# Moving one product per unit from VectorE to POOL in the rounds of a two-layer sequence kernel, with the sum behind it a slot later

**Profile.** How to read it: one execution, slowest core, us unless ns; L and a number is a source line. 1 busy time by engine, 2 the same in 40 slices (tenths; PEclk the granted TensorE clock), 3 DMA queues, 4 the chain that set the end, 5 groups by cost and what they waited for, 6 DMA issues and landing times. The chain is left out here.

```text
span 733.1 us, 6246 instructions
## 1 busy us (share of the span) xinstructions
PE 556.6 (76%) x1994; PEld 389.8 (53%) x1994; DVE 556.2 (76%) x658; ACT 422.6 (58%) x558; POOL 258.3 (35%) x190
## 2 busy tenths in 40 slices
PE   4889888705665566664579997784989997799998
PEld 1343334303544444443357686552778865578886
DVE  6999999849999999987547989648787896431112
ACT  6245254389999999967336875336468644411110
POOL 3985765600000000000055976255488554200000
PEclk9999999956788888887689999787899999999999
DMA  8000000012211111110130110012401012130001
GB/s 287 2 1 1 29 29 1 37 42 63 74 43 43 44 43 43 44 43 0 56 117 15 30 44 29 14 44 93 152 29 44 15 30 71 59 114 1 1 0 59
DMA packets 17969, 34.54 MB, mean 47 GB/s; under 512 B 2640, under 2 KB 2768, under 8 KB 17936
## 3 DMA queue, kind: packets, MB, share of 16 engines
q1 hardware_dynamic: 17936, 34.14, 14.3%
HBM read 25.74 MB, written 8.39 MB: 47 GB/s over the span
## 5 line engine op out<-in xcount | busy, mean ns | idle before, releaser
L1379 DVE TENSOR_TENSOR ps_u<-act_h,ps_u 128x512 f32<-128x512 f32 x33 | 22.8, 692 | 82.4 <-PE ps_u L1288 75.7
L270 POOL TENSOR_TENSOR xl<-base,xh 128x512 fp32r<-128x512 f32 x3 | 4.2, 1434 | 221.6 <-ACT xh L264 221.6
L1087 ACT ACT_TABLE_LOAD x54 | 69.3, 1283 | 8.1 <-PEq L760 7.1
L1127 ACT ACTIVATE hh<-ps_u 128x512 fp32r<-128x512 f32 x33 | 19.7, 597 | 93.4 <-DVE ps_u L1379 93.4
L1288 PE MATMUL ps_g<-xh,wh 128*128 128x512 f32 x108 | 46.7, 432 | 24.1 <-DVE xl L1472 15.5
L175 PE MATMUL ps_u<-xh,wh 128*128 128x512 f32 x36 | 23.4, 650 | 48.0 <-DVE wl L882 48.0
L891 DVE COPY_PREDICATED even_leaves<-bits_pair,odd_leaves 128x3072 f32<-128x3072 uint8 x13 | 46.5, 3578 | 12.3 <-ACT even_leaves L812 12.3
L1133 ACT ACTIVATE act_h<-ps_g 128x512 f32<-128x512 f32 x33 | 19.7, 598 | 59.1 <-PE ps_g L1288 58.9
L1288 PE MATMUL ps_g<-xh,wl 128*128 128x512 f32 x108 | 46.0, 425 | 0.0
L1288 PE MATMUL ps_g<-xl,wh 128*128 128x512 f32 x108 | 45.6, 422 | 0.0
L1288 PE MATMUL ps_u<-xh,wh 128*128 128x512 f32 x108 | 44.4, 411 | 0.8 <-DVE hl L1385 0.7
(11 more groups left out here) (292 smaller groups left out, 1766.4 us busy)
## 6 DMA issues: line engine op xcount, KB each, us to landing
idx_pair<-in_idx SPq DMA_DIRECT2D x15, 384.0 KB, 3.0
kb<-in_k SPq DMA_DIRECT2D x16, 256.0 KB, 2.7
idx_sb<-in_idx SPq DMA_DIRECT2D x7, 384.0 KB, 3.1
kb_first<-in_k SPq DMA_DIRECT2D x8, 256.0 KB, 4.6
xb_first<-in_x SPq DMA_DIRECT2D x8, 256.0 KB, 4.8
base_rounds<-in_x SPq DMA_DIRECT2D x8, 256.0 KB, 4.8
xs_rounds<-in_x SPq DMA_DIRECT2D x8, 256.0 KB, 2.9
x_scratch<-base_rounds SPq DMA_DIRECT2D x8, 256.0 KB, 2.0
```

The source lines that it names most:

```text
L270: of.tensor_tensor(self.v["xl"][:, c, :], self.v["base1"][:, c, :], self.v["xh"][:, c, :].bitcast(F32), ALU.subtract).then_inc(self.S["x_l ...
L1087: nc.scalar.preload_act_table_set(name)
L1127: nc.scalar.activation(hh[j % 2][:, :], ps_u[:, :], ACT.Copy).then_inc(S["h_hi"], 1)
L1379: V.tensor_tensor(ps_u[:, :], act_h, ps_u[:, :], ALU.mult).then_inc(S["h_full"], 1)
```

**Old kernel.**

- median of 3 runs: 734.77 us (734.12 to 736.57)
- the profiled execution's own time: 734.86 us
- span of its trace: 733.1 us
- busy TensorE, VectorE, ScalarE, POOL: 556.6, 556.2, 422.6, 258.3 us
- TensorE's chain of feed-forward products begins without further gaps (last row): 632.66 us

**Task.**

```python
ek  = exp(minimum(k, 30.0));  ekv = ek * k
nf, df = forward scans over time of ekv, ek      # a = a * decay + ekv, b = b * decay + ek
nb, db = the same scans in reverse
euk = exp(minimum(u + k, 30.0))                  # the capped exponential
num = nf + nb - ekv + euk * k                    # euk * k is the product that moves
den = df + db - ek + euk
base = sigmoid(r) * (num / maximum(den, 1e-8)) * (0.8 + 0.2 * tf)

x = x + layer0_ffn(bi_wkv(x, k, k, w0, u0, cond))   # softmax, top 8, sum of weights, mixed biases
x = x + layer1_ffn(bi_wkv(x, k, k, w1, u1, cond))   # lut[idx] weights; silu(gate) * up; down; INTER = 1376
```

**Change tried.** For units of layer 1, the product euk * k (`lifted` times `kb`) is issued by POOL in a new step `lift`, right behind `guard` of the same unit, instead of by VectorE. VectorE's `numerator` of such a unit, which is then only the second instruction, stands one slot later, between `start_back` and `finish`. POOL's four `add_x` move by one part, from the first step of a slot (ahead of `guard`) to behind `refine`. Layer 0's units are as before.

```diff
--- before.py
+++ after.py
@@ -940,7 +940,7 @@
     GATE_AT = ((25, 25, 25, 25), (49, 49, 49, 49))
     XHI_AT = ((25, 25, 25, 25), (49, 49, 49, 49))
     XLO_AT = ((25, 26, 25, 26), (49, 50, 49, 50))
-    ADD_AT = ((21, 21, 21, 21), (45, 45, 45, 45))
+    ADD_AT = ((22, 22, 22, 22), (46, 46, 46, 46))
     MIXED_AT = ((21, 21, 22, 22), (45, 45, 46, 46))
     LOGITS_AT, PICKED_AT, SPREAD_AT = (20, 50), (24, 56), (26, 58)
     MIX_AT = ((27, 28, 29, 30), (60, 61, 62, 62))
@@ -1221,6 +1221,10 @@
                 pool.wait_ge(S["den_part"], u + 1)
                 G.tensor_scalar(den[u % 2], den[u % 2], DEN_MIN, None, ALU.max).then_inc(S["den_ready"], 1)
 
+            def lift(u):
+                pool.wait_ge(S["den_part"], u + 1)
+                G.tensor_tensor(lifted, lifted, kb[u % 2][:, :], ALU.mult).then_inc(S["lifted"], 1)
+
             def refine(u):
                 pool.wait_ge(S["recip_done"], u + 1)
                 G.tensor_tensor(den[u % 2], den[u % 2], rec[u % 2], ALU.mult).then_inc(S["newton"], 1)
@@ -1262,6 +1266,8 @@
                 end_steps(3 * u)
                 if u >= 1:
                     guard(u - 1)
+                    if unit(u - 1)[3] == 1:
+                        lift(u - 1)
                 if 1 <= u < U:
                     low(u)
                 if u >= 1:
@@ -1406,8 +1412,9 @@
                                        op0=ALU.mult, op1=ALU.add).then_inc(S["den_part"], 1)
 
             def numerator(u):
-                dve.wait_ge(S["den_part"], u + 1)
-                V.tensor_tensor(lift_at(u), lift_at(u), kb[u % 2][:, :], ALU.mult).then_inc(S["lifted"], 1)
+                if unit(u)[3] == 0:
+                    dve.wait_ge(S["den_part"], u + 1)
+                    V.tensor_tensor(lift_at(u), lift_at(u), kb[u % 2][:, :], ALU.mult).then_inc(S["lifted"], 1)
                 dve.wait_ge(S["lifted"], u + 1)
                 dve.wait_ge(S["back_scans"], 2 * u + 2)
                 V.scalar_tensor_tensor(out=lift_at(u), in0=s[u % 2][:, 1, :], scalar=columns(ecoef, u), in1=lift_at(u),
@@ -1514,6 +1521,8 @@
                     forward(u, 1, ekv[u % 2])
                     start_back(u)
                 if u >= 1:
+                    if unit(u - 1)[3] == 1:
+                        numerator(u - 1)
                     finish(u - 1)
                 if now[1] is not None:
                     take(now[1])
@@ -1528,7 +1537,8 @@
                     if now[2] is not None:
                         take(now[2])
                     denominator(u)
-                    numerator(u)
+                    if layer == 0:
+                        numerator(u)
                     if now[2] is not None:
                         low_of(now[2])
                     mix_steps(3 * u + 2)
```

**Predicted.** In layer-1 slots TensorE was taken to wait for the VectorE, ScalarE and POOL loop, each row's last unit deciding. Terms 0 - 1.6 - 0.2 gave about -1.8 us, forecast 733.0 us, range 729.5 to 736.5.

**Effect.** Slower: a run takes 0.52% more time than it did.

The changed kernel takes 737.72 us (median of 20 runs, 735.57 to 741.58), the kernel before 734.13 us (20 runs). The ratio is 1.0052, 95% interval 1.0039 to 1.0064: slower by 0.5%. The forecast was 733.0 us, range 729.5 to 736.5. In the changed file `lift` is line 1226; the Newton step moved from L1226 to L1230, the adds from L1241 to L1245, VectorE's sum from L1413 to L1420, its quotient from L1420 and L1427 to L1427 and L1434.

A forecast was written before the change was run, and what follows sets the result against it.

The forecast's parts named there:

- The first round: Layer-1 units of the first row: adds about 2.1 us late, about 2 us won back at the last unit, near 0.
- The second round: Layer-1 units of the second row: unit 13 gives 1.6 us, the last unit 0.2, about -1.8 us.
- first step: Second round, unit 13: product and sum, some 1.67 us, leave VectorE's limiting path; gain 1.6 us.
- The second step: Second round: the denominator's guard no longer stands behind the adds, where ScalarE waited 4.06 us; pays for the later adds.
- The last unit: Second round, last unit: another gain of 0.5 us or less, entered as 0.2 us in the sum.
- The rival at 737 us: Late adds hold VectorE 4 us in first round, 2 won back; second round loses its gain; slower had chance 0.22.
- The last turn: Program behind the row's last unit and feed-forward: claimed to follow at a fixed length, with no term in the sum.

**Why the prediction was wrong.**

**The main cause.** The kernel became slower because POOL's four adds of the residual now stand behind the Newton step of the unit, which waits for ScalarE's reciprocal. The changed kernel with the adds alone put back ahead of that step, and the product still on POOL and the sum still a slot later, took 729.53 us, 0.43% faster than the kernel before; the adds' move alone, on the kernel before, took 741.56 us, 1.19% slower; both together are the measured 737.72 us. With the adds directly ahead of the Newton step and all other work of POOL in front of them it took 730.39 us. So it is the Newton step with its wait for the reciprocal, and not the product that POOL gained.

**How the wait reaches the end.** There are two rounds, for batch rows 2 and 3 (units 0 to 7 and 8 to 15, of which 4 to 7 and 12 to 15 are of layer 1), and behind them a last turn of feed-forward work on TensorE. ScalarE makes the reciprocal only after a copy that needs VectorE's take (its multiplication of the gate by TensorE's up product); in the first round the take itself waited 5.09 us for TensorE. VectorE, done with its take, then wants the first add, and TensorE wants VectorE's addition for its next mixture product. In the changed kernel POOL was idle 7.12 us for the reciprocal in the first round and 1.94 us in the second, VectorE waited 4.19 and 4.25 us for the first add (none before), and TensorE's wait for these additions rose from 5.5 to 11.9 us.

**The first round was forecast at about 0 and took 0.43 us more: right in kind, with larger terms.** The prediction had the adds late behind the reciprocal, the work ahead some 2.1 us earlier, VectorE's additions 2.1 us late, and some 2 us won back at the last unit. Counted from unit 4's denominator, the weighing ahead of the adds came 3.5 us earlier, the first addition 1.7 us later, and unit 7's denominator 1.5 us later; by the first product of the next row 1.1 us of that was back. From the weighing to that product the kernel before took 37.6 us, the changed kernel 41.5 and the changed kernel with its adds put back 37.7: the late adds cost 3.8 us in this round, and the earlier work ahead of them paid for most of it.

**The second round was forecast at -1.8 us and took 1.45 us more: here the prediction failed.** Its first step was that unit 13 gives 1.6 us, because product and sum (1.67 us) leave the path for a place where VectorE waits for the reciprocal anyway. But in the kernel before VectorE hardly waits there. Its waits for the reciprocal in the layer-1 stretches of both rounds (us in total, times, longest; of the reciprocal's other tile, `rec_rounds`, there is one more, of 0.2 us):

```profile
DVE act_h L1420 <- ACT bits_pair L1113: 1.3, 2, 1.1
```

The longest of them, 1.1 us, is at the last unit; units 13 and 14 have none. VectorE's timeline of the kernel before, the takes of unit 13's and the next slot and the quotients of units 13 and 14, each in two halves:

```profile
578.51 0.70 DVE L1379 TENSOR_TENSOR ps_u<-act_h,ps_u 128x512 f32<-128x512 f32 x1 [2.07 <-PE ps_u L1288]
...
587.56 0.68 DVE L1379 TENSOR_TENSOR ps_u<-act_h,ps_u 128x512 f32<-128x512 f32 x1
...
592.79 0.74 DVE L1420 SCALAR_TENSOR_TENSOR act_h<-act_h,osc,bits_pair 128x512 f32<-128x512 f32 x1
593.56 0.98 DVE L1427 SCALAR_TENSOR_TENSOR base<-den_rounds,act_h 128x512 f32<-128x512 f32 x1
...
612.12 0.74 DVE L1420 SCALAR_TENSOR_TENSOR act_h<-act_h,osc,rec_rounds 128x512 f32<-128x512 f32 x1
612.90 0.69 DVE L1427 SCALAR_TENSOR_TENSOR base<-den_rounds,act_h 128x512 f32<-128x512 f32 x1
```

The take at 587.56 had no wait. With 1.67 us taken from in front of it, it started at 586.39, after 1.02 us of waiting for TensorE's up product; counted from the take in the slot before (578.51 and 577.99), that is 0.65 us of gain. And the quotient at 592.79 had no wait for a reciprocal (nor had that of unit 14 at 612.12), so the sum put in front of it (0.74 us) took all of that back: counted the same way, unit 13 was finished 0.1 us later than before. The sum had moved, not left. With the adds alone put back ahead of the Newton step the second round took 54.17 us against 54.15 before, so the product and the sum gave nothing there, where 1.8 us had been forecast.

**The second step was that the guard, no longer behind the adds, pays for the later adds.** The reciprocal of unit 14 did come earlier, at 603.43 us instead of 609.42, but nobody could use it: in VectorE's fixed order the quotient stands behind the additions, the first of which waited 4.25 us for the adds. Unit 14 was finished 1.55 us later than before, counted from the same take, and only 0.13 us later with the adds put back ahead of the Newton step, so 1.4 us of it are the adds'. They also ran beside that quotient and held it (last section). The two things were set against each other as if they lay on one path; the adds' lateness was on it and the reciprocal's earliness was not. The last unit, at 0.2 us in the sum, gave 0.1.

**The rival at 737 us came close, in its number partly by luck.** The prediction's strongest way to slower had VectorE held 4 us by the late adds (measured 4.19 and 4.25) and the second round without its gain, and that is what happened. But it put 2 us on the first round, which took 0.43 us more, and nothing on the last turn, which took 1.27 us more.

**The last turn was taken as fixed and took 1.27 us more.** No instruction of it was changed. TensorE's first 16 us of it, before and after (stretch, length, busy time and instructions of each engine, granted clock, DMA):

```profile
632.70:648.70 16.00, 16.00 (x61) 12.55 (x62) 5.49 (x7) 1.79 (x3) 0.95 (x1) 0.89 0.47 160
```

```profile
633.60:649.60 16.00, 16.00 (x56) 12.51 (x57) 5.51 (x7) 1.79 (x3) 0.98 (x1) 0.81 0.39 133
```

The granted clock is 0.81 instead of 0.89, that is more time at the lower of its two levels, 1.2 and 2.4 GHz: a product takes 0.63 us at the lower and 0.40 at the higher, and TensorE does 56 of them in this stretch instead of 61. TensorE had been idle 4.83 us ahead of it, 4.57 before. The kernel with the adds' move alone shows 0.83, the two with product and sum moved but the adds ahead of the Newton step show 0.89 and 0.90. The kernel that makes product and sum a slot later, both on VectorE, and is slow for another reason (748.5 us), shows 0.81. So this part goes with the slower kernels in these traces, but no run isolates what sets the clock there.

**What stays open.** The stretch of feed-forward and layer 0 between the two layer-1 stretches takes 64.8 to 67.0 us over the six traces and doesn't follow the adds. It follows the granted clock: 0.98 at 64.79 us (both kernels with the adds ahead of the Newton step), 0.97 at 65.37, 0.94 at 66.44 and at 66.61 (the kernel before), 0.93 at 66.96 (the changed kernel), with the same products in all. So 1.8 us of what the kernels with the adds ahead of the Newton step gain on the kernel before stands there; the first round gave 3.3 and 5.5 us in their traces. Why the clock differs from trace to trace is not shown.

**What to carry to other kernels.**

On an engine with a fixed order, the place of a step is what it waits behind: a step that others want must stand ahead of an instruction with a long wait, however short that instruction is itself (here 1.3 us, with a wait of 7.12). An earlier result is a gain only if the engine that uses it can take it up; before adding gains and losses, see whether they lie on one path. And work moved to a later place is free only where that very engine is idle there, unit by unit: look at the wait in front of the instruction that it will stand before, in every round.

**What the hardware showed that was not expected.**

The first half of VectorE's quotient, which takes 0.75 us alone, took up to 1.90 us beside POOL. All its times in the layer-1 slots, before and after (min/median/max in ns, first and last start, shapes):

```profile
L1420 DVE SCALAR_TENSOR_TENSOR act_h<-act_h,osc,rec_rounds x4: 737/744/1882, 444.8 to 612.1; 128x512 f32<-128x512 f32 x4
L1420 DVE SCALAR_TENSOR_TENSOR act_h<-act_h,osc,bits_pair x4: 741/750/752, 461.0 to 623.3; 128x512 f32<-128x512 f32 x4
```

```profile
L1427 DVE SCALAR_TENSOR_TENSOR act_h<-act_h,osc,rec_rounds x4: 754/1650/1898, 442.8 to 612.2; 128x512 f32<-128x512 f32 x4
L1427 DVE SCALAR_TENSOR_TENSOR act_h<-act_h,osc,bits_pair x4: 909/1237/1592, 458.7 to 625.0; 128x512 f32<-128x512 f32 x4
```

POOL beside the quotients of units 13 and 14 (592.49 and 612.18):

```profile
591.79 1.94 POOL L1204 TENSOR_SCALAR idx_pair<-kb 128x512 f32<-128x512 f32 x1
...
612.07 1.27 POOL L1245 TENSOR_TENSOR base_rounds<-base_rounds,xs_rounds 128x512 f32<-128x512 f32 x1 [0.68 <-DMA xs_rounds<-in_x]
```

Unit 14's quotient began at 612.18 and ended at 613.90, 0.56 us after POOL's add that ran from 612.07 to 613.34. The takes, which read one operand from PSUM, stay between 0.67 and 0.70 us. The Trainium skill's page "SBUF — State Buffer", section "SBUF: two separate sides", says that VectorE and GpSimd share a pair of SBUF ports as an exclusive lock, held for the whole instruction, and that a VectorE operation with two SBUF inputs needs it against a GpSimd operation that reads SBUF; by that rule the quotient waits for the add to end, and the trace agrees with it (1.72 us instead of 0.75). Beside a POOL operation with one tensor input the trace agrees only in part: unit 13's quotient was held, but only to 0.91 us, and ended at 593.40, 0.33 us ahead of POOL's TENSOR_SCALAR that ran from 591.79 to 593.73. Before the change one of the eight quotients was held, after it seven took 0.9 us or more. So moving work between VectorE and POOL is not only a matter of POOL's idle time: it changes which of VectorE's operations are held. These holds are not what made the kernel slower: with the adds put back ahead of the Newton step five of the eight quotients are still held (0.91 to 1.89 us), and that kernel took 729.53 us.
